# Decoder layer with soft experts on eight cores: the combining softmax kept slot by slot, with all mixes behind the last expert

## The edit

The combining softmax stays in slot rows. VectorE takes the maximum over the four log tiles and the two experts in each, TensorE transposes what is left (two transposes), VectorE reduces it to one maximum for each token, and TensorE spreads that over all partitions with two transposes of a broadcast column. VectorE subtracts it in place from the four log tiles. ScalarE takes the exponentials in place, behind the Gelu of the last expert. VectorE rounds the four tiles and VectorE and GpSimd compute two remainders each. The outputs of all experts stay in memory with two more columns, one and zero, so that the mix gives the softmax's sum as column 256. All mixes come at the end, first the eight of token tile 0, then those of tile 1, and each tile's result is divided by its sum.

TensorE does the first layer of expert 0 ahead of the last slot inputs, and runs first layers two experts ahead of second layers. Hidden values have six banks and three places for their halves; weight halves have three places, then two more in the memory of expert 3's and 4's weights. The loads of the weights of experts 5 to 7 wait for the first layer and for the split of the expert whose place they take, and no longer for its second layer. Near the start, four fp32r fill products in each of two waits become two and one fp32 products, and the first warming stretch has ten instead of nine.

```diff
-OUT_PLACES = 3
+OUT_COLS = D + 2
+DEPTH = 3
 ROWS = 4
 DMA = 16
 EARLY = 2
 LATE = 3
-WARM = 9
+WARM = 10
...
+    outs_at = keep.at + 4 * unit
...
-    later = Memory(nc, keep.at + 5 * unit)
-    row_exp, b2, comb_t = later.sb("row_exp", [P, T, E * SLOTS]), later.sb("b2", [P, E, D]), later.halves("comb_t", [P, T, E, P])
-
-    w2_split = [Memory(nc, at).halves(f"w2_split{i}", [P, HK, D]) for i, at in enumerate((keep.at + 3 * unit, slot_t_at))]
+    later = Memory(nc, outs_at)
+    outs_split = later.halves("outs", [P, E, OUT_COLS])
+    log, b2, comb_t = later.sb("log", [P, EP, 2 * S]), later.sb("b2", [P, E, D]), later.halves("comb_t", [P, E, S])
+
+    comb_at = later.at - 2 * E * S * 4
+    w2_split = [Memory(nc, at).halves(f"w2_split{i}", [P, HK, D]) for i, at in enumerate((keep.at + 3 * unit, slot_t_at, comb_at))]
+    for i in (1, 2):
+        hi_at, lo_at = keep.at + i * C * HID * 4, keep.at + (LATE * C * HID + i * HK * D) * 4
+        w2_split.append(Halves(Memory(nc, hi_at).sb(f"w2_late_hi{i}", [P, HK, D], F32R), Memory(nc, lo_at).sb(f"w2_late_lo{i}", [P, HK, D], F32R)))
...
+    def w2_place(e):
+        return w2_split[e % DEPTH if e < 2 * DEPTH else e - DEPTH]
...
-        return bank[4 + (2 * e + n) % 4].rearrange("p (k s) -> p k s", k=HK // 2)
+        return bank[2 + (2 * e + n) % (2 * DEPTH)].rearrange("p (k s) -> p k s", k=HK // 2)
...
             def load_expert(e):
+                if e >= EARLY + LATE:
+                    sp.wait_ge(h_psum, 2 * (e - EARLY - LATE + 1))
                 sp.dma_start(w1_of(e), by_chunk(a["w1"][e])).then_inc(w_in[e], DMA)
+                if e >= EARLY + LATE:
+                    sp.wait_ge(w2_lo, e - EARLY - LATE + 1)
                 sp.dma_start(w2_of(e), by_chunk(a["w2"][e])).then_inc(w_in[e], DMA)
 
             for e in range(EARLY):
...
             for e in range(EARLY, EARLY + LATE):
                 load_expert(e)
             for e in range(EARLY + LATE, E):
-
-                sp.wait_ge(o_psum, e - EARLY - LATE + 1)
                 load_expert(e)
...
-                part = w2_split[e % RING]
+                part = w2_place(e)
+                if e >= 2 * DEPTH:
+                    pool.wait_ge(w2_lo, e - DEPTH + 1)
                 nc.gpsimd.tensor_tensor(part.lo[:], w2_of(e), part[:].hi_value(), ALU.subtract).then_inc(w2_lo, 1)
 
             for e in range(E):
                 split_weights(e)
+
+            def split_combine(j):
+                pool.wait_ge(comb_hi, j + 1)
+                to = comb_t[:, 2 * j:2 * j + 2].rearrange("p e n -> p (e n)")
+                nc.gpsimd.tensor_tensor(to.lo, log[:, j], to.hi_value(), ALU.subtract).then_inc(comb_ready_pool, 1)
+
+            split_combine(0)
+            split_combine(2)
...
-            def row_exponentials(t):
-                act.wait_ge(row_max_ready, t + 1)
-                nc.scalar.activation(row_exp[:, t, :], pair_of_banks(2 * t), ACT.Exp, bias=row_max[:, t:t + 1],
-                                     accum_out=comb_sum[:, t:t + 1]).then_inc(row_exp_ready, 1)
+            def combine_exponentials(j):
+                act.wait_ge(shifted, j + 1)
+                nc.scalar.activation(log[:, j], log[:, j], ACT.Exp).then_inc(comb_exp_ready, 1)
 
             col_exponentials(0)
             copy_logits(0)
...
             copy_logits(3)
             copy_inputs(1)
             split_dispatch(3)
-            row_exponentials(0)
             copy_inputs(2)
-            row_exponentials(1)
             copy_inputs(3)
 
 
+            def round_weights(e):
+                act.wait_ge(w_in[e], 2 * DMA)
+                if DEPTH <= e < 2 * DEPTH:
+                    act.wait_ge(o_psum, e - DEPTH + 1)
+                elif e >= 2 * DEPTH:
+                    act.wait_ge(h_psum, 2 * (e - DEPTH) + 2)
+                nc.scalar.copy(w2_place(e).hi[:], w2_of(e)).then_inc(w2_hi, 1)
+
             for e in range(E):
-                if e == 1:
-
-                    act.wait_ge(comb_psum, T)
-                    nc.scalar.copy(comb_t.hi[:, T - 1].rearrange("p e n -> p (e n)"), pair_of_banks(2)).then_inc(comb_hi, 1)
                 for n in range(2):
                     act.wait_ge(h_psum, 2 * e + n + 1)
                     hidden = hidden_bank(e, n)
...
                         m = nc.scalar.activation(hidden[:, k, :], hidden[:, k, :], ACT.Gelu, bias=b1[:, e, n * HK // 2 + k:n * HK // 2 + k + 1])
                     m.then_inc(h_ready, 1)
                     act.wait_ge(h_ready, 2 * e + n + 1)
-                    if e >= RING:
-                        act.wait_ge(o_psum, e - RING + 1)
-                    nc.scalar.copy(hid_split.hi[:, e % RING, n * HK // 2:(n + 1) * HK // 2], hidden).then_inc(h_hi, 1)
-                if RING <= e + 1 < E:
-
-                    act.wait_ge(w_in[e + 1], 2 * DMA)
-                    act.wait_ge(o_psum, e)
-                    nc.scalar.copy(w2_split[(e + 1) % RING].hi[:], w2_of(e + 1)).then_inc(w2_hi, 1)
+                    if e >= DEPTH:
+                        act.wait_ge(o_psum, e - DEPTH + 1)
+                    nc.scalar.copy(hid_split.hi[:, e % DEPTH, n * HK // 2:(n + 1) * HK // 2], hidden).then_inc(h_hi, 1)
+                if e == 0:
+                    round_weights(RING)
+                elif RING <= e < E - 1:
+                    round_weights(e + 1)
+            for j in range(EP):
+                combine_exponentials(j)
...
-            def row_maximum(t):
-                dve.wait_ge(row_psum, t + 1)
-                nc.vector.tensor_reduce(row_max[:, t:t + 1], pair_of_banks(2 * t), AX.X, ALU.max, negate=True).then_inc(row_max_ready, 1)
-
-            def split_combine(t):
-                dve.wait_ge(comb_psum, t + 1)
-                to = comb_t[:, t].rearrange("p e n -> p (e n)")
-                if t == 0:
-                    nc.vector.tensor_copy(to.hi, pair_of_banks(0)).then_inc(comb_hi_dve, 1)
-                    dve.wait_ge(comb_hi_dve, 1)
-                else:
-                    dve.wait_ge(comb_hi, 1)
-                nc.vector.tensor_tensor(to.lo, pair_of_banks(2 * t), to.hi_value(), ALU.subtract).then_inc(comb_ready, 1)
+            def slot_maxima():
+
+                dve.wait_ge(log_ready, EP)
+                for i in range(2):
+                    nc.vector.tensor_tensor(pair_max[:, i], log[:, 2 * i], log[:, 2 * i + 1], ALU.max).then_inc(pair_max_ready, 1)
+                dve.wait_ge(pair_max_ready, 2)
+                nc.vector.tensor_tensor(pair_max[:, 0], pair_max[:, 0], pair_max[:, 1], ALU.max).then_inc(pair_max_ready, 1)
+                dve.wait_ge(pair_max_ready, 3)
+                nc.vector.tensor_tensor(pair_max[:, 1, :S], pair_max[:, 0, :S], pair_max[:, 0, S:], ALU.max).then_inc(slot_max_ready, 1)
+
+            def token_maxima():
+
+                dve.wait_ge(max_psum, 1)
+                nc.vector.tensor_reduce(token_max[:], bank[1][:, :S].rearrange("p (t n) -> p t n", t=T), AX.X, ALU.max).then_inc(token_max_ready, 1)
+
+            def shift(j):
+
+                dve.wait_ge(spread_psum, 1)
+                rows = log[:, j].rearrange("p (s n) -> p s n", s=2)
+                nc.vector.tensor_tensor(rows, rows, along(bank[1][:, :S], "p (a n) -> p a n", (P, 2, S), a=1), ALU.subtract).then_inc(shifted, 1)
+
+            def round_combine(j):
+                dve.wait_ge(comb_exp_ready, j + 1)
+                dve.wait_ge(o_psum, E - RING)
+                nc.vector.tensor_copy(comb_t[:, 2 * j:2 * j + 2].rearrange("p e n -> p (e n)").hi, log[:, j]).then_inc(comb_hi, 1)
+
+            def split_combine(j):
+                dve.wait_ge(comb_hi, j + 1)
+                to = comb_t[:, 2 * j:2 * j + 2].rearrange("p e n -> p (e n)")
+                nc.vector.tensor_tensor(to.lo, log[:, j], to.hi_value(), ALU.subtract).then_inc(comb_ready, 1)
 
...
-                raw, place = bank[e % 2][:, :D], outs_split[:, e % OUT_PLACES, :]
+                raw, place = bank[e % 2][:, :D], outs_split[:, e, :D]
                 dve.wait_ge(o_psum, e + 1)
-                if e >= OUT_PLACES:
-                    dve.wait_ge(mix_psum, T * (e - OUT_PLACES + 1))
...
-            row_maximum(0)
-            row_maximum(1)
-
-
-            split_combine(0)
+
+            def sum_columns():
+
+                dve.wait_ge(fill_psum, EP)
+                nc.vector.memset(one_zero[:, 0:1], 1.0)
+                nc.vector.memset(one_zero[:, 1:2], 0.0).then_inc(ones_set, 1)
+                dve.wait_ge(ones_set, 1)
+                shape = (P, E, 2)
+                nc.vector.tensor_copy(outs_split.hi[:, :, D:], along(one_zero[:], "p (a n) -> p a n", shape, a=1))
+                nc.vector.tensor_copy(outs_split.lo[:, :, D:], along(one_zero[:, 1:2], "p (a n) -> p a n", shape, a=1)).then_inc(ones_set, 1)
+
+            slot_maxima()
             split_hidden(0)
+            token_maxima()
+            split_hidden(1)
+            for j in range(EP):
+                shift(j)
+            split_hidden(2)
+            sum_columns()
```

(128 more changed lines are left out.)

## The computation

```python
logits = einsum('nd,esd->nes', xn, sn)              # 256 tokens, 8 experts x 128 slots
dispatch = softmax(logits, axis=0)                  # over the tokens, for each slot
combine = softmax(logits.reshape(n, e * s), axis=-1)  # over all 1024 slots, for each token
slots = einsum('nd,nes->esd', xn, dispatch)
h = gelu(einsum('esd,edh->esh', slots, w1) + b1)    # 256 -> 1024
eo = einsum('esh,ehd->esd', h, w2) + b2             # 1024 -> 256
out = einsum('md,nm->nd', eo.reshape(e * s, d), combine)
x = x + out
```

## Where the time went without the edit

| what | value |
|---|---|
| time, median of 3 | 168.0 us (165.88 to 168.04) |
| profiled execution, its own time | 166.1 us |
| its span, slowest core (core 6) | 164.3 us |
| spans of the other cores | 161.8 to 163.0 us |
| TensorE busy | 155.9 us, 95% |
| ScalarE busy | 109.4 us, 67% |
| VectorE busy | 96.9 us, 59% |
| GpSimd busy | 84.6 us, 51% |
| TensorE share of the chain that ended last | 65% |
| granted TensorE clock | 1.0 in nearly all slices |

### One profiled run, no edit

How to read it: one execution, slowest core, us unless ns; L and a number is a source line. 1 busy time by engine, 2 the same in 40 slices (tenths; PEclk the granted TensorE clock), 3 DMA queues, 4 the chain that set the end, 5 groups by cost and what they waited for, 6 DMA issues and landing times.

```text
span 164.3 us, 4059 instructions; the slowest of 8 cores (161.8 to 164.3 us)
## 1 busy us (share of the span) xinstructions
PE 155.9 (95%) x1573; PEld 136.1 (83%) x1573; DVE 96.9 (59%) x226; ACT 109.4 (67%) x341; POOL 84.6 (51%) x76
## 2 busy tenths in 40 slices
PE   7899999999999999988889999989999999999992
PEld 7789766867767876565688899989999999999991
DVE  4353976359558959798747859367343352414352
ACT  3067966999736749696317981999957868685600
POOL 4249525984845705585250007960758467393800
PEclk9999999999999999999999999999999999999999
DMA  3899999920000009899991000000799994000001
GB/s 79 219 303 288 307 314 297 281 89 0 4 0 0 6 4 256 270 242 318 325 342 46 0 0 4 0 0 0 205 317 258 311 311 140 0 4 0 0 0 64
DMA packets 13986, 23.02 MB, mean 140 GB/s; under 512 B 784, under 2 KB 11024, under 8 KB 13840
## 3 DMA queue, kind: packets, MB, share of 16 engines
q1 hardware_dynamic: 13968, 22.77, 46.2%
HBM read 22.51 MB, written 0.26 MB: 139 GB/s over the span
## 4 chain that ended last, share of the span: by engine, by line
PE 65%; DVE 11%; ACT 11%; issue 3%; DMA 3%; DVEq 2%; POOL 2%; SPq 1%; POOLq 0%
PE banks L1570 13%; PE banks L114 9%; PE banks L115 8%; PE banks L116 8%; PE banks L1242 6%; PE banks L1303 4%; DMA queries<-in_queries 3%; PE banks L1167 3%; DVE neg_max L864 3%; ACT col_prob L720 3%; PE banks L1200 2%; PE banks L1332 2%; DVE w_split_hi L1083 1%; ACT row_exp L742 1%; ACT log L726 1%
## 5 line engine op out<-in xcount | busy, mean ns | idle before, releaser
L391 POOL TENSOR_TENSOR prob<-prob,rsum 128x512 f32<-128x512 f32 (+2 forms) x24 | 23.8, 1001 | 18.8 <-DVE rsum L871 14.7
L573 ACT ACTIVATE prob<-banks,neg_max 128x256 f32<-128x256 f32 (+1 forms) x64 | 26.0, 428 | 6.5 <-DVE neg_max L864 6.0
L503 POOL TENSOR_TENSOR w_split_lo<-early_w,w_split_hi 128x2048 fp32r<-128x2048 f32 x4 | 19.1, 4790 | 19.1 <-DVE w_split_hi L1083 13.9
L1089 DVE TENSOR_TENSOR hid_lo<-banks,hid_hi 128x512 fp32r<-128x512 f32 x16 | 11.1, 692 | 24.7 <-ACT hid_hi L780 24.7
L503 POOL TENSOR_TENSOR w_split_lo<-late_w,w_split_hi 128x2048 fp32r<-128x2048 f32 x4 | 18.4, 4593 | 13.2 <-ACT w_split_hi L785 13.2
L775 ACT ACTIVATE banks<-banks,lasting 128x128 f32<-128x128 f32 x64 | 17.8, 344 | 3.0 <-PE banks L1570 2.7
L114 PE MATMUL banks<-w_split_hi,hid_hi 128*128 128x256 f32 x64 | 18.7, 292 | 0.5 <-DVE hid_lo L1089 0.5
L116 PE MATMUL banks<-w_split_lo,hid_hi 128*128 128x256 f32 x64 | 18.1, 283 | 0.0
L115 PE MATMUL banks<-w_split_hi,hid_lo 128*128 128x256 f32 x64 | 18.1, 283 | 0.0
L864 DVE TENSOR_REDUCE neg_max<-banks 128x2 f32<-128x512 f32 (+1 forms) x24 | 15.5, 671 | 3.2 <-PE banks L1242 2.5
L1570 PE MATMUL banks<-inp,early_w 128*128 128x128 f32 x128 | 14.9, 275 | 0.0
(11 more groups left out here) (172 smaller groups left out, 399.4 us busy)
## 6 DMA issues: line engine op xcount, KB each, us to landing
early_w<-in_w SPq DMA_DIRECT2D x8, 1024.0 KB, 13.6
late_w<-in_w SPq DMA_DIRECT2D x8, 1024.0 KB, 15.4
slot_emb<-in_slot_embeds SPq DMA_DIRECT2D x1, 1024.0 KB, 14.1
b<-in_b SPq DMA_DIRECT2D x1, 1024.0 KB, 6.9
cross_kv<-in_cross_kv SPq DMA_DIRECT2D x1, 641.0 KB, 8.4
cross_q<-in_cross_q SPq DMA_DIRECT2D x1, 641.0 KB, 10.7
values<-in_values SPq DMA_DIRECT2D x1, 384.0 KB, 6.6
out<-in_out SPq DMA_DIRECT2D x1, 384.0 KB, 8.7
```

The lines of the kernel that those rows point to most:

```text
L391: nc.gpsimd.tensor_tensor(rows, rows, along(rsum[:, g % ROWS, own], "p (s a) -> p s a", (P, own.stop - own.start, size), a=1), ALU.mult).t ...
L503: nc.gpsimd.tensor_tensor(part.lo[:], w2_of(e), part[:].hi_value(), ALU.subtract).then_inc(w2_lo, 1)
L573: m = nc.scalar.activation(prob[:, r, s * size:(s + 1) * size], score_bank(g)[:, s * size:(s + 1) * size], ACT.Exp, bias=neg_max[:, r, s:s ...
```

## A guess before measuring

TensorE was taken to bound the kernel where the change acts; 3.8 - 0.5 + 0.5 - 0.3 + 0.2, about 3.7 us, off what lies between the profiled 166.1 and median 168.0 us gave 163.5 us, range 161.6 to 166.0.

## Measured

Run time went up by 4.3%.

The changed kernel is slower: 172.69 us median of 4 runs (172.42 to 173.31), against 166.94 us (164.77 to 168.04) for the kernel before on the same chip. The ratio is 1.0432, with a 95% interval of 1.0384 to 1.0481. The prediction was 163.5 us.

What follows compares the result with a forecast made beforehand.

Steps and rivals of the forecast that it cites:

- That TensorE bounds the stretch: Experts' part, 110.65 to 161.05 us: TensorE busy for all 50.40 us, so the end moves by its removed work and holes.
- What is taken away and comes back: TensorE's transposes: 16 of logits and 16 of exponentials go, 3.8 us together; four come back, about 0.5 us.
- one wait of 0.46 us gone: First second-layer product's wait for its hidden remainder, 0.46 us, should go, as two more first layers stand ahead.
- an end handed over in two parts: At the very end each tile's result is handed over by itself, worth 0.2 us at most.
- The allowance of 0.3 us for shifts and output halves: VectorE's shifts ahead of expert 1's second layer and the last expert's output halves before its mix: 0.3 us for both.
- That the other engines keep pace with TensorE: For an expert without a mix in between, TensorE takes 6.5 us and ScalarE 5.3 us; later exponentials fit beside second layers.
- The strongest way to a slower kernel: ScalarE behind at both ends, shifts and remainders holding TensorE 2 to 3 us each: about 170 us; slower by over 2%, 0.04.

## Afterwards

### Why the prediction was wrong

The forecast was 163.5 us, with a chance of 0.04 for a kernel slower by over 2%. It took 172.69 us where the kernel before took 166.94.

**The main cause.** Four maximum instructions of VectorE, new with the combining softmax by slots, have both inputs in SBUF and stand right behind the rounding of the first expert weights, which is what sets GpSimd's splits going. A split is GpSimd's subtraction that gives the low halves of an expert's weights. While one runs they are held: three of 128x512 took 5.0, 5.0 and 4.87 us, and took 0.68 to 0.69 us with GpSimd idle. TensorE's queue had their transposes between the first layers of experts 1 and 2, so it stood still for 9.4 us, its granted clock fell from 1.0 to 0.5, from 2.4 to 1.2 GHz, and on the slowest core the next first layer took 6.39 us for 3.74. With GpSimd's splits made to wait for the maxima, and nothing else changed, the kernel took 161.0 to 161.2 us where the changed kernel had 172.69; with the maxima put ahead of the rounding it took 161.11 us, 0.967 of the kernel before (0.958 to 0.976). With the weight loads kept out of that stretch it stayed at 173.5 us and the maxima at 5.0 us, so the loads have no part in it.

The Trainium skill, page "SBUF — State Buffer", section "Who interferes with whom", says that a VectorE instruction with two SBUF inputs contends with a GpSimd instruction that reads SBUF, because its second input comes through a read interface that both engines share, that the shared ports are an exclusive lock, and that the order of issue decides which of the two waits. The traces agree where the split starts first: the held maxima of 128x512 end 0.5 to 0.6 us behind a split's end, and with one operand taken from PSUM 128x256 takes 0.47 us in the middle of a split. They agree for the other order as well, in the kernel before: a remainder of GpSimd (`rel_lo`, 128x504) took 1.26 us where it started first (core 1) and 1.77 us where it started beside a running VectorE product with both inputs in SBUF (core 6).

**That TensorE bounds the stretch.** This was right for the kernel before and for the change without the stall: with the maxima first, TensorE is busy for 58.70 of 58.70 us. It was wrong for the kernel as changed, where TensorE waited for VectorE once, for 9.4 us.

**What is taken away and comes back.** 32 transposes at 3.8 us out and four at 0.5 us in, one wait of 0.46 us gone, and an end handed over in two parts. The forecast was 3.7 us for the experts' part, and it holds for the kernel without the stall. From the start of VectorE's last dispatch remainder (`disp_lo`, just ahead of the experts) to the end of the span every core before takes 66.3 to 66.6 us, and 62.3 to 62.5 us with GpSimd held off or the maxima first: 4.1 us less at the median. The four transposes cost 0.35 us there (105.50 to 105.72 us and 109.30 to 109.43 us). The allowance of 0.3 us for shifts and output halves was not needed.

**That the other engines keep pace with TensorE.** This is the step that failed. ScalarE was added up for each expert, and VectorE was looked at in two places only, the shifts and the last output halves; neither cost TensorE anything. The maxima were priced nowhere, and nothing was asked about what GpSimd does beside them: TensorE waited 9.4 us for them, against the 0.3 us allowed for VectorE in all. In the experts' part the kernel before gave no warning, as VectorE's large instructions with two inputs read one of them from PSUM there: a remainder of 128x1024 took 1.22 us while a split ran. Near its start it did, though not on the core of its page. Two masked-query products of 128x512, both inputs in SBUF, took 0.69 us each on core 6, where no instruction of GpSimd had started ahead of them. On each of the other seven cores at least one, beside an instruction of GpSimd, took 1.48 to 1.77 us. On core 6 and on core 1:

```profile
L823 DVE TENSOR_TENSOR q_masked<-q_tok,consts x2: 686/689/692, 9.9 to 10.5; 128x512 f32<-128x512 f32 x2
...
L823 DVE TENSOR_TENSOR q_masked<-q_tok,consts x2: 1541/1607/1673, 9.1 to 10.7; 128x512 f32<-128x512 f32 x2
```

**The strongest way to a slower kernel.** It was put at 170 us, by ScalarE falling behind at both ends of the experts' part. The side was right and the mechanism was not: ScalarE held up nothing, and one wait for VectorE in the middle, with the clock that fell in it, was the whole loss.

**The sum as measured.** By the medians of the cores, from the last dispatch remainder to the end:

| part | us |
|---|---|
| kernel before | 66.4 |
| less work and waits of TensorE (66.4 to 62.3) | -4.1 |
| held maxima, clock kept up by filling the wait with products (62.3 to 72.0) | +9.7 |
| clock that falls in the wait (72.0 to 73.8) | +1.8 |
| changed kernel | 73.8 |

**What stays open.** The kernel with the maxima first gains 5.3 us against the kernel before, 1.2 more than the 4.1. The span of the median core accounts for 4.1: 162.4 to 163.1 us in seven executions of the kernel before, 158.8 us with the maxima first. The rest lies with the slowest core, which was 1.3 to 3.6 us above the median core there and 0.3 to 0.8 us here. In both kernels that fill the first waits with fp32r products of zeros (the kernel before, and the changed one with GpSimd held off and the old fills put back), one core of the profiled execution ran its first query products at up to 0.80 us each and not 0.38, and was 1.1 us behind the next latest core at the last dispatch remainder. A second core of the latter had a single one of 0.80 us. No core did so in the six profiled executions that fill with fewer fp32 products; the longest such product there took 0.62 us. That may be the rest, but late cores aren't confined to the old fills (one execution with GpSimd held off had two cores 3.4 and 4.3 us above its median core, at a clock of 0.99), the run that put the old fills back came out at a lowered clock, and the share isn't shown by a time.

### What to carry to other kernels

Before a VectorE instruction with two SBUF inputs is put on the critical path, look at what GpSimd runs at that moment: here 0.69 us became 5.0 us, and the price is what is left of GpSimd's instruction, not the length of VectorE's. Look at all cores, as engines meet on some and not on others. Two cures cost nothing here: putting VectorE's instructions ahead of what starts GpSimd (161.11 us), and letting GpSimd wait for them, some 3.5 us (161.0 to 161.2 us). Taking one operand from PSUM frees only the instruction that does so, and its worth isn't shown by a time. And when a change gives an engine new instructions, price each of them with what runs beside it, not only the stage that looked busiest.

### What the runs showed of the hardware that was not expected

A held instruction makes next to no progress while it is held: 128x512 (0.69 us alone) and 128x256 (0.43 us alone) both lasted until the split beside them ended, and 0.3 to 0.6 us longer. The remainders of the combining weights show it once more, in the tail of the changed kernel:

```profile
158.44 1.41 POOL L523 TENSOR_TENSOR comb_t_lo<-log,comb_t_hi 128x512 fp32r<-128x512 f32 x1 [2.90 <-DVE comb_t_hi L1112]
...
158.73 1.67 DVE L1117 TENSOR_TENSOR comb_t_lo<-log,comb_t_hi 128x512 fp32r<-128x512 f32 x1
...
162.41 0.69 DVE L1117 TENSOR_TENSOR comb_t_lo<-log,comb_t_hi 128x512 fp32r<-128x512 f32 x1
```

The first of VectorE's two waits for GpSimd's 1.41 us and takes 1.67, the second takes 0.69. There it cost nothing, since the mixes began only at 162.17 us.

The query products that took up to 0.80 us did so while the record of the granted clock stood at 1.0 in that stretch. There only the durations showed it.
